# A four-layer graph kernel on eight cores: moments a place later, neighbours and square root elsewhere, a second set of sums and banks

## The chip, the cores and the metric

The kernel runs on the 8 cores of one Trainium2 chip, each core on 16 of the 128 graphs, with no traffic between them. A core has five engines, each with its own instruction stream, which meet at semaphores: PE (TensorE, matrix products), DVE (VectorE), ACT (ScalarE), POOL (GpSimd) and SP (SyncE, which issues most DMAs). The time is device microseconds of the slowest core; the median of three runs before is 478.3 us (477.75 to 479.01).

## The reference

The input is 128 graphs of 64 nodes with 128 features, and a 64 x 64 adjacency for each. Four layers follow, and behind each the input is added and every node is normed to mean 0 and deviation 1.

- Layer 0, two rounds: for each pair (i, j) of a graph `relu(Wi h_i + Wj h_j + b1)`, weighted with the adjacency and summed over j, times W2, added to h.
- Layer 1, attention: scores `relu(p_i + q_j) . a2` for each pair, masked where the adjacency is 0, softmax over j, the weighted sum of the neighbours' linear map, plus the node's own, relu.
- Layer 2: for each pair `relu(hi_i + hj_j + b1) W2`, a layer norm over the features of each pair, then the sum weighted with the adjacency.
- Layer 3: neighbours gathered with the normed adjacency (self loops added), a linear map, relu.

## The kernel before

A core holds its 16 graphs as 8 units of two graphs, in two groups of four units. The program writes out by hand the order of every engine; nothing is scheduled. Its parts follow each other in time:

**Layer 0, steps 0 to 15** (two rounds of 8 units; up to 157 us). In a step, PE spreads a unit's rows over 1024 pair columns in PSUM (L410), eight times, in places k = 0 to 3 with two halves b each. DVE takes each of these with a maximum into SBUF, `near_form` (L608), and PE sums them with the adjacency as weights, `near_weigh` (L457). ACT copies the sums out (L559); POOL picks the own block, builds the base that they are added to (`near_base`: two to four operations into `f_sums`) and adds the new x (`near_join`, L681). Most steps are ring steps: they use three PSUM banks, and POOL and ACT take one of the eight pieces off DVE. The last two steps of a part use two banks, since the third is by then used by the next layer's linear part. DVE takes the statistics of a finished unit (`near_stats`, L616), aggregates them per group (`norm_var`, L768), ACT takes the square root (`norm_std`, L773) and DVE its reciprocal (`norm_rstd`, L779); ACT then scales x into the next layer's input (L794). The last ring step of layer 0 is 13; its statistic is that of unit step 11.

**Layer 1, attention** (157 to about 228 us). A group has 16 tiles of 2048 pairs, scored at 16 positions. DVE forms most of them (`l1_form`, L876); POOL forms five in group 0 and six in group 1 (`l1_pool_form`, L888), and ACT does their relu (L893), at the positions in `POOL_POS`. PE scores a tile with 4 matmuls (`l1_score`, L905). When all 16 are scored, DVE masks and takes maxima (`l1_top` L950, `l1_cut` L959), ACT the exponential (L965), DVE the sums, POOL the weights (L976). PE turns the weights (L983), ACT copies them into blocks (L993), PE combines them with the neighbours (`l1_combine`, L1015), DVE takes the result with its statistics (`l1_take`, L1024). The neighbours `hn` are turned by PE with 32 small transposes (`l1_neighbours_pe`, L336) and copied by ACT (L1006). Group 0's combination runs inside group 1's positions. The last positions of group 1 are scored between the first tiles of layer 2.

**Layer 2, the deviation of each pair** (218 to about 386 us), in 32 tiles of the same kind: DVE forms (`l2_form`, L1057), a relu by ACT (L1075) or, for the tiles in `CLIPPED_BY_DVE`, a clip by DVE (L1063); PE multiplies in two halves of one bank each (`l2_product`, L1092), ACT squares (L1099), PE sums the squares (`l2_mean`, L1111).

**Layer 2, the weighted sum, steps 16 to 23**, the same steps as in layer 0 with the adjacency over the deviation as weights (ring steps 19 to 21), and **layer 3** behind and between the last of them, in three groups of 4, 2 and 2 units: ACT stages (L1152), PE gathers (L1170), ACT copies (L1177), PE maps (L1184), DVE scales (L1193), adds (`l3_take`, L1203) and takes statistics, then roots as above, and the result is scaled by DVE and ACT in turn (L1212, L1218) and sent off by SP.

Two rules of the order matter here. An engine runs its stream strictly in order, so a wait holds up all that stands behind it on that engine. And a buffer is freed by its last reader's semaphore: there are four pair buffers and two of POOL's tiles (`pool_tile`, which also holds layer 2's squares).

Of the kernel before, what the change touches and what calls it, by code (L numbers as in the profile page):

```python
# [18 lines left out]
ALU = mybir.AluOpType  # L19
# [41 lines left out]
POOL_POS = ((4, 6, 9, 12, 14), (1, 3, 6, 8, 11, 13))  # L61
# [5 lines left out]
CLIPPED_BY_DVE = tuple(range(2, NG * TILES, 2))  # L67
# [115 lines left out]
def program(nc, out, x_nodes, x_feats, adj_cross, adj_diag, adj_nodes_d, adj_rows_d,  # L183
# [12 lines left out]
    with ctx:  # L196
# [53 lines left out]
        f_sums = sb("f_sums", [P, 3, D])  # L250
# [24 lines left out]
        s_t = sb("s_t", [P, CH])  # L275
        y = x0
# [37 lines left out]
        l3 = sems("l3", "staged xs_in gathered gathered_out o_filled o_sum x_new y_dve y_act")  # L314
# [303 lines left out]
        def near_stats_by(v, s, k):  # L618

            first, last_ring = (NEAR_L0, NEAR - 3) if l2b(s) else (NU, NEAR_L0 - 3)  # L620
            if near_ring(s):
                at = s - 3 if k == 0 and near_ring(s - 1) else s - 2 if (s, k) == (last_ring, 3) else -1
            else:
                at = s - 2 if k == 2 else -1
            if at >= first:
                near_stats(v, at)
# [46 lines left out]
        def near_total(s):  # L673

            return f_sums[:, 0 if l2b(s) else 2, :]
# [46 lines left out]

        def near_finish(g_eng, s):
            near_base(g_eng, s)
            near_join(g_eng, nc.gpsimd, s)
# [91 lines left out]
        def l1_lin_pe(pe, g, j):  # L817
# [3 lines left out]
            else:  # L821
                mat, src = ((WSELF, flat_xt(xt1, g)), (WNB, flat_xt(xt1, g)), (A1I, hs[:, g, :]), (A1J, hn[:, :]))[j - 1]
# [3 lines left out]
        def l1_lin_act(act, g, j):  # L826
            act.wait_ge(l1["lin_filled"], 5 * g + j + 1)
            if j == 2:
                after(act, l1["n_filled"], g)
# [7 lines left out]
            else:  # L837
                dst, bias = ((hs[:, g, :], C_BSELF), (hn[:, :], C_BNB), (p1[:, g, :], C_A1B))[j - 1]
# [156 lines left out]
        def l1_neighbours_pe(pe, g):  # L995
# [4 lines left out]
            for n in range(GU):  # L1000
                m = for_both_parities(wide[1][:, 2 * n * D:2 * (n + 1) * D], hn[:, n * P:(n + 1) * P], ident[:, :])
# [64 lines left out]
        def l2_relu(act, tile):  # L1066
            slot = forms[:, form_slot("l2", tile), :]
            if tile == 0:
                act.wait_ge(l2["formed"], 1)
                nc.scalar.activation(slot[:, 0:2 * CH], slot[:, 0:2 * CH], ACT.Relu).then_inc(l2["relued"], 1)  # L1070
                act.wait_ge(l2["formed"], 2)
                nc.scalar.activation(slot[:, 2 * CH:4 * CH], slot[:, 2 * CH:4 * CH], ACT.Relu).then_inc(l2["relued"], 1)
            else:
# [708 lines left out]
```

## Time and profile before

| | us |
|---|---|
| timed runs, median (lowest to highest) | 478.3 (477.75 to 479.01) |
| profiled execution | 478.75 |
| its span on the slowest core, 7 (other cores) | 475.9 (472.6 to 474.6) |
| busy: PE, DVE, ACT, POOL | 429.3, 386.8, 263.9, 229.1 |

The profiled execution's time holds its span and 2.85 us around it. Busy time of PE is the sum of its matmuls with their pipeline; 90% of the span means that PE sets the pace in most stretches, not in each. The page's line of the granted PE clock (tenths of full speed, 40 slices of 11.9 us) shows 9 nearly everywhere, 7 in the slices from 154.7 and from 190.4, and 5 in the last.

### The profile page before, as it was taken

How to read it: one execution, taken by the hardware profiler on the slowest of the kernel's cores; microseconds unless marked ns; L12 is line 12 of the kernel's file. 1: busy time of each engine (PE TensorE's matmuls, PEld its weight loads, DVE VectorE, ACT ScalarE, POOL GpSimd, SP SyncE). 2: the span in 40 equal slices, each digit the busy share in tenths (PEclk: the TensorE clock that was granted, in tenths of full speed). 3: DMA queues.
4: the chain of work that ended last, by engine and by line, in shares of the span. 5: the costliest groups of instructions: out<-in, count | busy, mean ns of one | idle time of the engine just before them, and what ended most of it. 6: DMA issues, size and time to landing. Idle time of an engine off the chain costs nothing.

```text
span 475.9 us, 7181 instructions; the slowest of 8 cores (472.6 to 475.9 us)
## 1 busy us (share of the span) xinstructions
PE 429.3 (90%) x2578; PEld 156.7 (33%) x2578; DVE 386.8 (81%) x394; ACT 263.9 (55%) x473; POOL 229.1 (48%) x317
## 2 busy tenths in 40 slices
PE   3789999999979799788999899999999998998882
PEld 2233333333322242223233333333333233332331
DVE  5899999999998988879799461887544489998886
ACT  3157665555643367677586486677666633453323
POOL 2678888888962778890041000001033015798451
PEclk9999999999999799799999999999999999999995
DMA  3740000000000000000000000000000000000001
GB/s 101 210 121 12 15 11 12 15 10 17 11 9 1 1 1 1 1 0 1 0 1 0 0 1 1 1 1 0 0 3 12 3 10 10 9 12 14 1 1 44
DMA packets 12489, 8.05 MB, mean 17 GB/s; under 512 B 10272, under 2 KB 11296, under 8 KB 12456
## 3 DMA queue, kind: packets, MB, share of 16 engines
q1 hardware_dynamic: 11672, 6.20, 5.0%
q0 software_dynamic: 352, 1.08, 0.7%
q8 instruction: 20, 0.33, 0.3%
q10 hardware_dynamic: 432, 0.33, 0.3%
q14 instruction: 13, 0.11, 0.1%
HBM read 4.72 MB, written 0.52 MB: 11 GB/s over the span
## 4 chain that ended last, share of the span: by engine, by line
PE 62%; POOL 11%; DVE 10%; ACT 7%; issue 5%; DMA 3%; SPq 1%; POOLq 0%; ACTq 0%; DVEq 0%
PE wide L1092 21%; PE sums_b L457 12%; DVE pairs L608 5%; PE wide L410 5%; PE sums_b L1111 3%; PE side L1111 3%; POOL pool_tile L888 3%; PE side L410 2%; POOL pool_tile L432 2%; DMA spread<-parts 2%; PE sums_b L905 2%; PE side L905 2%; ACT pool_tile L1099 2%; PE misc L376 1%; DVE pairs L876 1%
## 5 line engine op out<-in xcount | busy, mean ns | idle before, releaser
L608 DVE TENSOR_TENSOR pairs<-wide,c_neg 128x1024 f32<-128x1024 f32 x130 | 153.9, 1215 | 7.6 <-PE wide L410 6.3
L1092 PE MATMUL wide<-pairs,w 128*128 128x512 f32 x256 | 121.3, 608 | 1.3 <-ACT pairs L1075 1.3
L457 PE MATMUL sums_b<-pairs,windows 128*32 128x512 f32 x768 | 102.3, 605 | 0.9 <-DVE pairs L608 0.7
L1057 DVE TENSOR_TENSOR pairs<-p,q 128x2048 f32<-128x2048 f32 (+1 forms) x33 | 73.5, 2245 | 34.6 <-PE wide L1092 24.6
L1099 ACT ACTIVATE pool_tile<-wide,cols 128x1024 f32<-128x1024 f32 x64 | 71.0, 1114 | 39.6 <-PE wide L1092 39.0
L608 DVE TENSOR_TENSOR pairs<-side,c_neg 128x1024 f32<-128x1024 f32 x46 | 56.1, 1219 | 17.5 <-PE side L410 17.3
L1092 PEld LDWEIGHTS wide<-pairs,w 128*128 128x128 f32 x256 | 45.0, 189 | 69.4 <-issue 64.1
L410 PE MATMUL wide<-spread,sel 64*128 64x512 bf16 x280 | 52.1, 391 | 8.0 <-DVE pairs L608 7.2
L559 ACT ACTIVATE r_sb<-sums_b,block_of 128x128 f32<-128x128 f32 x92 | 26.2, 368 | 40.6 <-PE sums_b L457 40.6
L432 POOL TENSOR_TENSOR pool_tile<-pool_tile,c_pos 128x1024 f32<-128x1024 f32 x16 | 37.9, 2368 | 15.3 <-ACT pool_tile L422 15.3
L876 DVE TENSOR_TENSOR pairs<-p,wide 128x2048 f32<-128x2048 f32 x19 | 42.3, 2278 | 1.0 <-ACT wide L846 1.0
L888 POOL TENSOR_TENSOR pool_tile<-p,q 128x2048 f32<-128x2048 f32 x11 | 39.7, 3622 | 6.0 <-PE side L905 5.1
L1134 POOL TENSOR_TENSOR weights<-inv_rows,adj_rows 128x512 f32<-128x512 f32 x2 | 2.6, 1288 | 79.8 <-DVE inv_rows L1128 79.8
L641 POOL TENSOR_TENSOR a_full<-a_sb,rows 128x128 f32<-128x128 f32 x23 | 14.4, 625 | 54.3 <-ACT a_sb L533 54.2
L1075 ACT ACTIVATE pairs<-pairs 128x2048 f32<-128x2048 f32 x16 | 30.4, 1902 | 1.2 <-DVE pairs L1057 1.2
L566 ACT COPY rt_sb<-misc 128x128 f32<-128x128 f32 x24 | 6.3, 264 | 43.7 <-PE misc L474 43.7
L410 PEld LDWEIGHTS wide<-spread,sel 64*128 64x128 bf16 x280 | 12.4, 94 | 54.1 <-DVE pairs L608 37.0
L653 POOL TENSOR_TENSOR r_half<-r_sb 128x256 f32<-128x256 f32 x23 | 16.8, 729 | 23.2 <-issue 21.9
L457 PEld LDWEIGHTS sums_b<-pairs,windows 128*32 128x32 f32 x768 | 15.6, 108 | 32.9 <-issue 24.5
L410 PE MATMUL side<-spread,sel 64*128 64x512 bf16 x104 | 20.5, 392 | 5.7 <-DMA spread<-parts 3.8
L893 ACT ACTIVATE pool_tile<-pool_tile 128x2048 f32<-128x2048 f32 x11 | 21.0, 1908 | 3.5 <-POOL pool_tile L888 3.5
L1063 DVE TENSOR_SCALAR pairs<-pairs 128x2048 f32<-128x2048 f32 x15 | 20.4, 1363 | 0.5
(199 smaller groups left out, 577.5 us busy)
## 6 DMA issues: line engine op xcount, KB each, us to landing
spread<-parts SPq DMA_DIRECT2D x142, 16.0 KB
w<-in_mats SPq DMA_DIRECT2D x1, 768.0 KB, 11.3
rows<-in_row_pack SPq DMA_DIRECT2D x1, 640.0 KB, 7.8
adj_rows<-in_adj_rows_d POOLq DMA_DIRECT2D x1, 512.0 KB, 5.2
adj_loops<-in_adj_diag POOLq DMA_DIRECT2D x1, 512.0 KB, 5.8
x<-in_x_nodes SPq DMA_DIRECT2D x1, 512.0 KB, 9.0
x_t<-in_x_feats SPq DMA_DIRECT2D x1, 384.0 KB, 7.1
adj_blocks<-in_adj_cross SPq DMA_DIRECT2D x1, 320.0 KB, 6.7
```

The lines of the kernel that those rows point to most:

```text
L410: m = nc.tensor.matmul(near_bank(n)[:, h * CH:(h + 1) * CH], sel[of_half, b, :], spread[of_half, s % 2, k * CH:(k + 1) * CH], start=True, ...
L432: nc.gpsimd.tensor_tensor(at, at, c_pos[:, s % 4].unsqueeze(2).to_broadcast([P, 2, 4, D]), ALU.add) \
L457: m = nc.tensor.matmul(near_sums[32 * q:32 * q + 32, :], windows[:, s % 4, q, 32 * k:32 * k + 32], pairs[:, pairs_slot(s, k), at * CH:(at ...
L559: m = nc.scalar.activation(r_sb[:, e, :], near_sums[:, e * D:(e + 1) * D], ACT.Copy, scale=block_of[:, e:e + 1])
L608: nc.vector.tensor_tensor(pairs[:, pairs_slot(s, k), b * 2 * CH:(b + 1) * 2 * CH].rearrange("p (h i d) -> p h i d", h=2, d=D), near_bank(n ...
L876: nc.vector.tensor_tensor(tile_out(forms[:, form_slot("l1", g, n), :]), a, c, ALU.max).then_inc(l1["formed"], 1)
L888: nc.gpsimd.tensor_tensor(tile_out(pool_tile[:, m % 2, :]), a, c, ALU.subtract).then_inc(l1["pooled"], 1)
L1057: nc.vector.tensor_tensor(out_of[:, rows_of], a[:, rows_of], c[:, rows_of], ALU.add) \
L1075: nc.scalar.activation(slot, slot, ACT.Relu).then_inc(l2["relued"], 1)
L1092: m = nc.tensor.matmul(wide[h][:, c * CH:(c + 1) * CH], w[:, W2C, :], forms[:, form_slot("l2", tile), (2 * h + c) * CH:(2 * h + c + 1) * C ...
L1099: nc.scalar.activation(squares[:, tile % 2, h, :], wide[h][:, :], ACT.Square, bias=cols[:, C_B2C:C_B2C + 1]) \
L1111: m = nc.tensor.matmul(scores[g][32 * q:32 * q + 32, :], window_mean[:, 31 - t:63 - t], squares[:, tile % 2, q // 2, (q % 2) * CH:(q % 2 + ...
```

## The change

Four pieces, in both ring parts, in the attention part and in the last layer:

- The statistic that stood at the end of the last ring step (place k = 3), and the four aggregations with it, stand behind the first place (k = 0) of the next step. ACT's square root of that group moves behind its copy of the sums. `f_sums` has two sets, by the step's parity; a base waits for the x of the step before the previous one; POOL computes both last bases ahead of the last addition.
- In the attention part, group 1's neighbours have a buffer of their own (`s_t`), and PE's transposes move: group 0's from position 5 of group 0 to position 0 of group 1, group 1's from position 12 to position 6. The turned weights come one position earlier, group 1's second linear piece (positions 7, before 8 and 9) too, and POOL's fourth tile goes to position 7. Position 13 is scored between the halves of layer 2's tile 0. A square root of a one, whose result nobody reads, stands ahead of the third relu of group 1 on ACT, and its table load ahead of it.
- Tile 1 of layer 2 is clipped by DVE. ACT's two half relus of tile 0 stand around the last relu of layer 1.
- In layer 3 the last group has banks (`wide[0]`, `wide[1]`) and columns of its own, DVE's norm of that group comes ahead of the sum of group 0, and DVE's share of the results of groups 0 and 1 goes to POOL.

```diff
-POOL_POS = ((4, 6, 9, 12, 14), (1, 3, 6, 8, 11, 13))
+POOL_POS = ((4, 6, 9, 12, 14), (1, 3, 6, 7, 11, 13))
...
-CLIPPED_BY_DVE = tuple(range(2, NG * TILES, 2))
+CLIPPED_BY_DVE = (1,) + tuple(range(2, NG * TILES, 2))
...
-            first, last_ring = (NEAR_L0, NEAR - 3) if l2b(s) else (NU, NEAR_L0 - 3)
-            if near_ring(s):
-                at = s - 3 if k == 0 and near_ring(s - 1) else s - 2 if (s, k) == (last_ring, 3) else -1
+            first = NEAR_L0 if l2b(s) else NU
+            if k == 0 and near_ring(s - 1):
+                at = s - 3
...
-            scaled, biased, base = (f_sums[:, k, :] for k in range(3))
-            after(g_eng, near["x_new"], s)
+            scaled, biased, base = (f_sums[:, s % 2, k, :] for k in range(3))
+            after(g_eng, near["x_new"], s - 1)
...
+            if tile == 0:
+                act.wait_ge(l1["scored"], scored_after(1, LATE_POS[0] - 1))
             nc.scalar.activation(squares[:, tile % 2, h, :], wide[h][:, :], ACT.Square, bias=cols[:, C_B2C:C_B2C + 1]) \
...
+            bank = wide[0] if g == 2 else sums_a
             for n, u in enumerate(L3_GROUPS[g]):
                 pe.wait_ge(l3["staged"], u + 1)
-                m = nc.tensor.matmul(sums_a[:, n * P:(n + 1) * P], xd[:, u, :], adj_loops[:, u, :], start=True, stop=True)
+                m = nc.tensor.matmul(bank[:, n * P:(n + 1) * P], xd[:, u, :], adj_loops[:, u, :], start=True, stop=True)
...
-            near_finish(g_eng, NEAR_L0 - 2)
+            near_base(g_eng, NEAR_L0 - 2)
             near_base(g_eng, NEAR_L0 - 1)
+            near_join(g_eng, nc.gpsimd, NEAR_L0 - 2)
...
-                    if (s, k) == (NU + GU + 1, 3):
+                    if (s, k) == (NU + GU + 2, 0):
                         norm_var(v, 0, 0)
...
-                if s == NU + GU + 2:
-                    norm_std(act, 0, 0)
                 near_copy_side(act, s)
                 if s == NU + GU + 3:
                     l1_lin_act(act, 0, 2)
                 near_act_sums(act, s)
+                if s == NU + GU + 2:
+                    norm_std(act, 0, 0)
...
+            nc.scalar.activation(sqrt_of_one[:, :], ones[:, :], ACT.Sqrt).then_inc(table_in, 1)
             l1_relu(act, 1, 2)
...
             for tile in range(NG * TILES):
                 l2_product(pe, tile, 0)
                 if tile > 0:
                     l2_mean(pe, tile - 1)
+                else:
+                    l1_score(pe, 1, LATE_POS[0] - 1)
```

How the streams change at three places. PE in the attention part, group 1, before: `window_a2` rows are scored positions, `weights` the transposes of the weights, `hn` the neighbours' transposes, `wide<-pairs,w` the products of layer 2 (the rows of the combination stand between these two pieces).

```order
L905 MATMUL sums_b<-pairs,window_a2 32x512 x4
L905 MATMUL sums_b<-pool_tile,window_a2 32x512 x4
L905 MATMUL sums_b<-pairs,window_a2 32x512 x4
L983 MATMUL misc<-ident,weights 128x128 x4
L905 MATMUL sums_b<-pool_tile,window_a2 32x512 x4
```

And now, the same place:

```order
L901 MATMUL sums_b<-pairs,window_a2 32x512 x4
L338 MATMUL wide1<-ident,hn 64x128 x16
L901 MATMUL sums_b<-pool_tile,window_a2 32x512 x4
L979 MATMUL misc<-ident,weights 128x128 x4
L901 MATMUL sums_b<-pairs,window_a2 32x512 x4
L901 MATMUL sums_b<-pool_tile,window_a2 32x512 x4
```

The transposes of the neighbours (`hn`) have come in behind position 0, and those of the weights stand one position earlier. PE at the end of that group and the first tiles of layer 2, before:

```order
L905 MATMUL sums_b<-pairs,window_a2 32x512 x4
L905 MATMUL sums_b<-pool_tile,window_a2 32x512 x4
L905 MATMUL sums_b<-pairs,window_a2 32x512 x4
L336 MATMUL wide1<-ident,hn 64x128 x16
L905 MATMUL sums_b<-pool_tile,window_a2 32x512 x4
L1092 MATMUL wide0<-pairs,w 128x512 x2
L1092 MATMUL wide1<-pairs,w 128x512 x2
L1092 MATMUL wide0<-pairs,w 128x512 x2
L1111 MATMUL side<-pool_tile,window_mean 32x512 x4
L1092 MATMUL wide1<-pairs,w 128x512 x2
```

And now:

```order
L901 MATMUL sums_b<-pairs,window_a2 32x512 x12
L901 MATMUL sums_b<-pool_tile,window_a2 32x512 x4
L901 MATMUL sums_b<-pairs,window_a2 32x512 x4
L1087 MATMUL wide0<-pairs,w 128x512 x2
L901 MATMUL sums_b<-pool_tile,window_a2 32x512 x4
L1087 MATMUL wide1<-pairs,w 128x512 x2
L1087 MATMUL wide0<-pairs,w 128x512 x2
L1108 MATMUL side<-pool_tile,window_mean 32x512 x4
L1087 MATMUL wide1<-pairs,w 128x512 x2
```

The neighbours' transposes are gone from here (they stand ahead of the linear part), and the pooled position has moved between the halves of tile 0. DVE around the last norm of layer 2, before (`agg` is the scaled layer 3, `x<-agg` its sum):

```order
L1193 SCALAR_TENSOR_TENSOR agg<-side,node,rows 128x128 x4
L687 TENSOR_TENSOR x<-misc,f_sums 128x128
L616 BN_STATS halves<-x 128x6 x2
L768 BN_AGGR mean_var<-halves 128x2 x2
L1203 SCALAR_TENSOR_TENSOR x<-agg,xs3 128x512
L1207 BN_STATS halves<-x 128x6 x4
L779 RECIPROCAL node<-std 128x2
L781 SCALAR_TENSOR_TENSOR node<-mean_var,node 128x2
```

And now:

```order
L618 BN_STATS halves<-x 128x6
L1203 SCALAR_TENSOR_TENSOR agg<-side,node,rows 128x128 x4
L689 TENSOR_TENSOR x<-misc,f_sums 128x128
L618 BN_STATS halves<-x 128x6
L766 BN_AGGR mean_var<-halves 128x2 x2
L777 RECIPROCAL node<-std 128x2
L779 SCALAR_TENSOR_TENSOR node<-mean_var,node 128x2
L785 TENSOR_TENSOR node<-node 128x2 x2
L1213 SCALAR_TENSOR_TENSOR x<-agg,xs3 128x512
L1217 BN_STATS halves<-x 128x6 x4
```

The reciprocal of the last group stands ahead of the sum of group 0 and its four statistics, and one statistic ahead of the scaling.

## Rows read from the trace of the kernel before

**Rows 1.** Page, part 5 (costliest groups): DVE's pair form; busy, mean ns, idle before

```profile
L608 DVE TENSOR_TENSOR pairs<-wide,c_neg 128x1024 f32<-128x1024 f32 x130 | 153.9, 1215 | 7.6 <-PE wide L410 6.3
```

**Rows 2.** Timeline, layer 0's ring end: start, duration, operation, [idle before <-releaser]

```profile
133.90 0.29 DVE L616 BATCH_NORM_STATS2 halves<-x 128x6 f32<-128x128 f32 x1 [0.56 <-POOL x L681]
...
137.22 1.14 ACT L559 ACTIVATE r_sb<-sums_b,block_of 128x128 f32<-128x128 f32 x4 [2.29 <-PE sums_b L457]
...
139.02 0.17 DVE L779 RECIPROCAL node<-std 128x4 f32<-128x4 f32 x1
```

**Rows 3.** Timeline, layer 2's ring end: PE's spread, DVE's statistic

```profile
436.06 0.39 PE L410 MATMUL wide<-spread,sel 64*128 64x512 bf16 x2
...
436.55 0.29 DVE L616 BATCH_NORM_STATS2 halves<-x 128x6 f32<-128x128 f32 x1 [1.32 <-POOL x L681]
```

**Rows 4.** Timeline, attention part, end of group 0

```profile
171.21 1.91 ACT L893 ACTIVATE pool_tile<-pool_tile 128x2048 f32<-128x2048 f32 x1
...
172.35 1.97 PE L336 MATMUL wide<-ident,hn 128*64 128x128 f32 x32
...
188.46 0.70 DVE L950 TENSOR_TENSOR side<-side,mask 128x512 f32<-128x512 f32 x1 [1.50 <-PE side L905]
```

**Rows 5.** Timeline, attention part, group 1

```profile
193.85 1.94 PE L905 MATMUL sums_b<-pool_tile,window_a 128*32 128x512 f32 x8 [4.11 <-ACT pool_tile L893]
...
194.45 1.04 POOL L976 TENSOR_TENSOR weights<-score_c,row_inv 128x512 f32<-128x512 f32 x1 [0.29 <-DVE row_inv L971]
...
203.11 0.69 DVE L1024 SCALAR_TENSOR_TENSOR x<-wide,xs 128x512 f32<-128x512 f32 x1 [2.19 <-PE wide L1017]
...
205.63 1.28 ACT L773 ACT_TABLE_LOAD   x1
206.24 7.20 POOL L888 TENSOR_TENSOR pool_tile<-p,q 128x2048 f32<-128x2048 f32 x2
...
207.22 0.18 DVE L779 RECIPROCAL node<-std 128x4 f32<-128x4 f32 x1 [2.09 <-ACT std L773]
...
209.43 0.63 PE L803 MATMUL side<-ident,xs 128*128 128x128 f32 x4 [1.93 <-ACT xs L794]
```

**Rows 6.** Timeline, PE, first tiles of layer 2's part

```profile
218.50 3.70 PE L1092 MATMUL wide<-pairs,w 128*128 128x512 f32 x8
...
223.49 1.98 PE L1092 MATMUL wide<-pairs,w 128*128 128x512 f32 x4 [1.28 <-ACT pairs L1075]
...
228.31 1.07 PE L905 MATMUL sums_b<-pairs,window_a 128*32 128x512 f32 x8
```

**Rows 7.** Line L1063 (duration ns min/median/max), and the timeline, POOL

```profile
L1063 DVE TENSOR_SCALAR pairs<-pairs x15: 1226/1227/3275, 223.1 to 359.5; 128x2048 f32<-128x2048 f32 x15
...
244.79 2.98 POOL L976 TENSOR_TENSOR weights<-score_c,row_inv 128x512 f32<-128x512 f32 x1 [31.35 <-DVE row_inv L971]
```

**Rows 8.** Windows, core 7: length, busy (instructions) by engine, PEclk, DMA share, GB/s

```profile
162.00:168.00 6.00, 6.00 (x28) 2.33 (x32) 4.51 (x3) 2.07 (x2) 6.00 (x2) 0.50 0.00 0
...
193.00:199.00 6.00, 5.15 (x24) 1.51 (x28) 5.96 (x6) 3.11 (x4) 5.30 (x3) 0.50 0.01 3
```

**Rows 9.** Windows, core 2

```profile
162.00:168.00 6.00, 4.70 (x79) 2.16 (x78) 5.93 (x9) 2.75 (x5) 5.87 (x3) 1.00 0.01 3
```

**Rows 10.** Timeline, last layer, DVE and ACT

```profile
463.47 0.29 DVE L687 TENSOR_TENSOR x<-misc,f_sums 128x128 f32<-128x128 f32 x1 [0.57 <-POOL f_sums L700]
...
464.47 0.29 ACT L773 ACTIVATE std<-mean_var,cols 128x2 f32<-128x2 f32 x1 [1.13 <-DVE mean_var L768]
...
465.84 0.15 DVE L779 RECIPROCAL node<-std 128x2 f32<-128x2 f32 x1
...
468.55 0.60 DVE L1212 TENSOR_SCALAR x<-x,node 128x128 f32<-128x128 f32 x2
...
470.05 0.61 DVE L1193 SCALAR_TENSOR_TENSOR agg<-side,node,rows 128x128 f32<-128x128 f32 x2 [0.90 <-PE side L1184]
...
472.15 0.17 DVE L779 RECIPROCAL node<-std 128x2 f32<-128x2 f32 x1 [0.23 <-ACT std L773]
```

More of the change, by code:

```diff
@@ L275, in program @@
         s_t = sb("s_t", [P, CH])
+        hn_of = (hn, s_t)
+        sqrt_of_one = sb("sqrt_of_one", [P, 1])
         y = x0
@@ L1067, in l2_relu, with l2_relu_half @@
             slot = forms[:, form_slot("l2", tile), :]
[L1068 to L1073, printed above, removed]
-                act.wait_ge(l2["formed"], tile + 2)
-                nc.scalar.activation(slot, slot, ACT.Relu).then_inc(l2["relued"], 1)
+            act.wait_ge(l2["formed"], tile + 2)
+            nc.scalar.activation(slot, slot, ACT.Relu).then_inc(l2["relued"], 1)
+        def l2_relu_half(act, h):
+            half = forms[:, form_slot("l2", 0), 2 * h * CH:2 * (h + 1) * CH]
+            act.wait_ge(l2["formed"], h + 1)
+            nc.scalar.activation(half, half, ACT.Relu).then_inc(l2["relued"], 1)
         def l2_product(pe, tile, h):
@@ L1174, in l3_copy @@
             act.wait_ge(l3["gathered"], g + 1)
-            after(act, l3["o_filled"], g)
-            width = P * len(L3_GROUPS[g])
-            nc.scalar.copy(s_t[:, 0:width], sums_a[:, 0:width]).then_inc(l3["gathered_out"], 1)
+            if g == 1:
+                act.wait_ge(l3["o_filled"], 1)
+            width, at = P * len(L3_GROUPS[g]), P * l3_at(g)
+            bank = wide[0] if g == 2 else sums_a
+            nc.scalar.copy(s_t[:, at:at + width], bank[:, 0:width]).then_inc(l3["gathered_out"], 1)
         def l3_output(pe, g):
@@ L1181, in l3_output @@
             pe.wait_ge(l2["sum_out"], NG)
-            after(pe, l3["o_sum"], L3_GROUPS[g].start)
+            if g == 1:
+                pe.wait_ge(l3["o_sum"], L3_GROUPS[g].start)
+            bank = wide[1] if g == 2 else proj
             for n in range(len(L3_GROUPS[g])):
-                m = nc.tensor.matmul(proj[:, n * D:(n + 1) * D], s_t[:, n * P:(n + 1) * P], w[:, L3T, :],
+                at = l3_at(g) + n
+                m = nc.tensor.matmul(bank[:, n * D:(n + 1) * D], s_t[:, at * P:(at + 1) * P], w[:, L3T, :],
                                      start=True, stop=True)
@@ L1266, in _ @@
                 near_sp(sp, s)
-            for g, of_group in enumerate(L3_GROUPS):
-                sp.wait_ge(l3["y_dve"], of_group.stop // 2)
-                sp.wait_ge(l3["y_act"], of_group.stop // 2)
+            for g in range(len(L3_GROUPS)):
+                if g == 2:
+                    sp.wait_ge(l3["y_dve"], 1)
+                else:
+                    sp.wait_ge(l3["y_pool"], 2 + g)
+                sp.wait_ge(l3["y_act"], 2 + g)
                 sp.dma_start(out[:, norm_group(3, g), :], y[:, norm_group(3, g), :]).then_inc(out_done, 16)
@@ L1516, in _ @@
             l1_relu(act, 0, 4)
-            l1_neighbours_act(act, 0)
             l1_copy_c(act, 1)
@@ L1654, in _ @@
             l1_score_c(pe, 1)
-            for pos in range(LATE_POS[0]):
+            for pos in range(LATE_POS[0] - 1):
                 l1_score(pe, 1, pos)
-                if pos == 2:
+                if pos == 0:
+                    l1_neighbours_pe(pe, 0)
+                if pos == 1:
                     pe.wait_ge(l1["c_out"], 2)
```

75 lines of the change are left out of this document (40 added, 35 removed).

## The prediction

> **What bounds the kernel now.** I read the cores first: core 7 has the longest span, 475.9 us of a chip where the shortest is 472.6. Its execution took 478.75 us, 2.85 us more than its span and 0.45 above the median of the timed runs (478.3). On the page PE is the busiest engine, DVE the next, and DVE's costliest line is the pair form of 1.215 us [rows 1]. Shares say little about single places, so I followed the chain of waits in order of time and opened the timeline where it leaves PE. It does so in four places, and the reader is to see in each who ends the wait. At 133.90 and at 436.55 DVE sits idle for x, which POOL adds last in its step [rows 2, 3]. Between 171 and 224 the attention part hands the chain from POOL to ACT to PE and back [rows 4 to 6]. After 463 everything is a string of short DVE and ACT operations [rows 10]. Between 230 and 400 the chain is mostly PE in its own order and then, up to 436, POOL in its ring steps, so what is gained at 224 should last; the change leaves both as they are.
>
> **The two moments.** The statistics of the last ring step, with their four aggregations, go behind the next step's first two forms (place k = 0). At the first place DVE loses its idle 0.56 us [rows 2]. The x that it waited for is then two forms old. ACT takes the square root behind the copy of the sums instead of ahead of it. That copy lasts 1.14 us at 137.22; it waits for PE, which waits for DVE's forms, so it also moves up, by about 1.1, to end at 137.25. The root needs 0.3 more (as at 464.47 [rows 10]), and DVE's reciprocal, at 139.02 before, wants it at 138.5. A slack of 0.9 us covers the new order; without it, DVE and with it the staging behind would wait. Gain 0.5. At the second place the idle time is 1.32 [rows 3]. The first form can start at once, but the second one's spread leaves PE only at 436.06 + 0.39, while the first form ends at 435.23 + 1.215 [rows 1]: with the signal, a gap of 0.1 to 0.2. So 1.32 becomes 1.0 to 1.15, and I take 1.0. The bounds are 0 for both (DVE waits for PE instead) and 1.9 (all of 0.56 and 1.32).
>
> **POOL's sums.** With two sets, the base of the part's last step is computed while the one before still waits for its output. This only fills idle POOL time; at the end it takes POOL out of DVE's 0.57 us wait at 463.47 [rows 10], of which 0.25 remains for PE. It is counted in the tail.
>
> **The attention part, by its milestones.** PE's 1.97 us of neighbour transposes leave group 0 [rows 4]. The position behind them now waits for ACT's relu, which ends at 171.21 + 1.91 = 173.12, instead of for the transposes, which ended at 174.32. From there ACT's relus and copies of the linear part take over as limit: followed through the timeline, only 0.35 of the 1.2 reaches the last position, and I bound it by 0 and 1.2: the mask at 188.46 starts at 188.1.
>
> In group 1 the position at 193.85 waits 4.11 us for ACT, and PE comes back at half clock: 5.15 us of its work between 193 and 199 ran at 0.50, which is 1.2 GHz [rows 5, 8]. Now the transposes stand in that gap and leave some 2.2 us of it, so I take the clock as kept; the same work then costs 2.6 less. But the weights are finished by POOL only at 194.45 - 0.35 + 1.04 = 195.1, and the transposes of the weights now stand one position earlier, so PE idles about 0.6. The combined result, which DVE waited for until 203.11, comes at 203.11 - 0.35 - 2.6 + 0.6 = 200.8; I take 200.9. The new place costs ACT a copy between two relus; it lies beside PE's position and POOL's weights, and the copy of the blocks that it delays still ends just before PE asks for it.
>
> The standard deviation follows the fourth relu. POOL's forms (7.20 for two, the last ending at 213.44 [rows 5]) and that relu move up by 1.25, limited by POOL's own chain. The table load of 1.28 at 205.63 [rows 5] goes ahead, into ACT's idle time. So the reciprocal at 207.22, where DVE sat 2.09, comes at 204.65. The first matmul of layer 2's linear part, at 209.43, follows at 206.9, the same 2.55 earlier.
>
> From there to the first product it was 9.07 (209.43 to 218.50 [rows 5, 6]). Now 1.97 of transposes are out of it and one position more, 0.95, is in: 8.0, so the product starts at 214.9. Between its halves stands the pooled position, 1.0 long. Its relu is behind POOL's last form, now ending at 212.25, and behind a half-tile relu that is done at 214.15; it ends 1.91 later, at 216.05, and PE asks for it at 216.8. Both halves (3.70) and the position end at 219.6, against 222.2 before. Then PE waited for ACT's relu of tile 1 until 223.49 (1.28 of it idle). DVE clips that tile instead: 1.23 [rows 7], done by 218. So tile 1 starts at 219.6, 3.9 us earlier, and the late position at 228.31 does the same.
>
> What DVE pays for the clip comes out at tile 3, whose form it starts 1.3 us after PE has freed the buffer; ACT's relu and square then end about when PE wants them. Also, layer 2's first form reads two buffers of SBUF and now starts at 211.85, while POOL's last form runs to 212.25. How such a pair goes is seen later: POOL's weights take 2.98 instead of 1.04, and the longest clip 3.275 instead of 1.227 [rows 5, 7]. So the loss has bounds of 0 and 2.0. I take 0.3, close to the 0.4 of overlap. The attention part gives 3.6.
>
> The Trainium skill, page "SBUF — State Buffer", section "Who interferes with whom", says that a DVE instruction with two SBUF inputs and a GpSimd instruction that reads SBUF lock each other out for a whole instruction. The rows just named agree. By it alone the form would wait 0.4, and the sum below would be smaller by 0.1.
>
> **The tail.** DVE's reciprocal at 465.84 [rows 10] stood behind the sum of group 0 and its four statistics. Now it follows the root, which ended at 464.76 and comes 0.45 earlier (0.25 of POOL's wait, 0.2 for one statistic taken ahead of it): 464.3, so 1.5 earlier, and with it the staging of the last group. Its gather, copy and output then deliver at 468.5 what DVE waited for until 470.05. But DVE does the same pieces of groups 0 and 1 first; before it reached its result operations at 468.55, and an aggregation of 0.25 is added: 468.8, so 1.25 is left. Its results (0.60 for two) go to POOL, which is idle; the single one of group 1 stood ahead of the last group's: 0.3 more. The wait of 0.23 for the last root is filled by the other group's reciprocals. POOL's staging now runs beside the sum that reads two SBUF buffers: minus 0.25. The own banks of the last group bring nothing alone, since its gather waited for staging. Gain 1.5, bounds 0.5 (only results and root) and 1.8.
>
> **Sum.** 0.5 + 1.0 + 3.6 + 1.5 = 6.6 us of 478.75, 472.15 for an execution like the profiled one. Against the median of the timed runs, 478.3, it is 471.7.
>
> **Rivals.**
> The clock falls in the shorter gap as well. For it: around 160 PE waits twice in short gaps for DVE's first forms, and in the 6 us from 162 on core 7 ran at 0.50 [rows 8] and core 2 at 1.00 [rows 9]; so short gaps go either way, and the slowest core sets the time. Against it: 2.2 us is half of 4.11. Then PE's positions after 193.5 run at half clock for a while, but part lies in the 0.6 us wait: 0.85 lost, 472.5.
> The Trainium skill, page "TensorE: Matmul & The Clock Gate", section "What's actually happening", says that the gate's watch runs freely and isn't set anew by the kernel's start. Cores that differ over the same gap agree with that; nothing above needs it.
>
> A moved wait takes the place of the old one: at both rings DVE waits for PE's spread or for the root, and 0.5 and 1.0 are gone; or the tail gives nothing, which costs the same. Against it stand the slacks worked out above. 473.2.
>
> The attention part's gain is given back in the tile loop: if the loop's first stalls (DVE's mask and maximum of group 1, ACT's exponential) were set by something that doesn't move, 0.5 + 1.0 + 1.5 = 3.0 is left: 475.3. Against it: these start from PE's positions, which move. The change doing nothing of what it says, within 1.4 us of 478.3, would need this and the rival before it.
>
> Slower: PE's work is spread thinner from 188 to 218, with gaps of 2.2, 0.6 and 1.4 us, and its clock could stay low through all of it. Each us of PE work there costs one more at 0.50. Of its 30 us less these gaps, 5.15 ran slow before; the gain is eaten from 2.6 + 6.6 us of extra cost on, so from some 9 us of work at half clock, and at 11 it is 480. Against it: after 199 the clock came back under the same work.
>
> **Chances.** Forecast 0.56 (its own range 470.2 to 472.4), clock in the gap 0.17, a moved wait or no tail 0.11, attention part given back 0.08, no change 0.04, slower 0.04. A measurement of this kernel tells 0.3% (1.4 us) from no change. All but the last two lie below that: faster 0.92, same 0.04, slower 0.04. The range takes the first three, with the bounds of the moments and of the tail: 469.8 to 474.5.
>
> **What would show it.** Right: no idle time for POOL's x before DVE's statistics; root's wait ahead of both reciprocals under 0.2; a granted clock near 1.00 from 193 to 199; take about 12.8 us behind the mask (14.65 before); a clip between the first two forms and no idle PE before tile 1's product; the last scale about 1.3 earlier from the end of the last step's sums. Wrong: PE waiting at the pooled position between the halves of tile 0, PE idle before tile 3, or DVE waiting for PE where it waited for POOL.

## The result and the profile after

The changed kernel takes 471.24 us (median; 469.98 to 471.58), 0.9846 of the time before (95% interval 0.9828 to 0.9864). The forecast was 471.7, in a range from 469.8 to 474.5. The profiled execution took 471.49 us; its span is 469.7 on core 7, again the slowest, and 465.7 to 468.6 on the others. Now and then an execution of any of these kernels, the one before included, takes 6 to 12% longer with a lower granted clock on the cores of one die; all times and ratios here leave such executions out.

Page of the changed kernel: busy time by engine, then the granted clock of PE in 40 slices of 11.7 us.

```profile
PE 427.6 (91%) x2578; PEld 156.5 (33%) x2578; DVE 387.7 (83%) x392; ACT 262.2 (56%) x473; POOL 230.8 (49%) x320
...
PEclk9999999999997999999999999999999999999995
```

Busy times hardly moved (PE 429.3 before, DVE 386.8): the gain is idle time. The two 7s of before (slices from 154.7 and 190.4 us) are gone; a new one begins at 140.9.

Timeline of core 7, layer 0's ring end (rows as in [rows 2]; the line numbers are those of the changed kernel):

```profile
135.49 0.28 DVE L618 BATCH_NORM_STATS2 halves<-x 128x6 f32<-128x128 f32 x1
135.95 1.14 ACT L561 ACTIVATE r_sb<-sums_b,block_of 128x128 f32<-128x128 f32 x4 [3.00 <-PE sums_b L459]
136.97 0.31 ACT L771 ACTIVATE std<-mean_var,cols 128x4 f32<-128x4 f32 x1
138.34 0.17 DVE L777 RECIPROCAL node<-std 128x4 f32<-128x4 f32 x1
140.76 0.63 PE L801 MATMUL side<-ident,xs 128*128 128x128 f32 x4 [1.70 <-ACT xs L792]
```

The statistic has no idle time in front of it, the root stands behind the copy, and the reciprocal does not wait. The last row is new to the argument: PE waits 1.70 for the staged x, where it waited 1.33 before. The reader should keep it in mind.

Timeline of core 7, attention part (answers to [rows 4 to 6]):

```profile
188.84 0.70 DVE L946 TENSOR_TENSOR side<-side,mask 128x512 f32<-128x512 f32 x1 [0.84 <-PE side L901]
...
194.23 1.06 PE L901 MATMUL sums_b<-pool_tile,window_a 128*32 128x512 f32 x8 [2.22 <-ACT pool_tile L889]
...
196.01 0.63 PE L979 MATMUL misc<-ident,weights 128*128 128x128 f32 x4 [0.71 <-POOL weights L972]
...
197.63 1.28 ACT L1544 ACT_TABLE_LOAD   x1
...
201.68 0.69 DVE L1020 SCALAR_TENSOR_TENSOR x<-wide,xs 128x512 f32<-128x512 f32 x1 [0.39 <-PE wide L1013]
...
205.29 0.18 DVE L777 RECIPROCAL node<-std 128x4 f32<-128x4 f32 x1 [1.59 <-ACT std L771]
205.59 7.27 POOL L884 TENSOR_TENSOR pool_tile<-p,q 128x2048 f32<-128x2048 f32 x2
...
212.23 5.04 DVE L1053 TENSOR_TENSOR pairs<-p,q 128x1024 f32<-128x1024 f32 x3
...
217.31 1.06 PE L901 MATMUL sums_b<-pool_tile,window_a 128*32 128x512 f32 x8
217.31 1.23 DVE L1059 TENSOR_SCALAR pairs<-pairs 128x2048 f32<-128x2048 f32 x1
218.31 3.70 PE L1087 MATMUL wide<-pairs,w 128*128 128x512 f32 x8
...
231.98 0.69 DVE L946 TENSOR_TENSOR sums_b<-sums_b,mask 128x512 f32<-128x512 f32 x1
```

PE's wait of 4.11 is 2.22, no longer with half clock behind it on this core; the table load stands in idle time; tile 1's product (second half of the 3.70 from 218.31) waits for nothing; and group 1's mask, which waited 1.16 for PE before, does not wait.

Timeline of core 7, the tail (answers to [rows 10]):

```profile
459.70 0.17 DVE L777 RECIPROCAL node<-std 128x2 f32<-128x2 f32 x1 [0.36 <-ACT std L771]
...
464.11 0.58 DVE L1203 SCALAR_TENSOR_TENSOR agg<-wide,node,rows 128x128 f32<-128x128 f32 x2
464.13 0.88 POOL L1228 TENSOR_SCALAR x<-x,node 128x128 f32<-128x128 f32 x2 [2.59 <-DVE node L779]
...
466.92 0.35 DVE L1222 TENSOR_SCALAR x<-x,node 128x128 f32<-128x128 f32 x1
```

Stretch by stretch on core 7, each from one operation's start to the next:

| stretch | before | after | change | forecast |
|---|---|---|---|---|
| up to layer 0's reciprocal | 139.02 | 138.34 | -0.68 | -0.5 |
| to group 1's reciprocal of the same norm (at 172.25 after) | 32.20 | 33.91 | +1.71 | 0 |
| to group 0's mask | 17.24 | 16.59 | -0.65 | -0.35 |
| to the reciprocal behind the take | 18.76 | 16.45 | -2.31 | -2.2 |
| to group 1's mask | 28.12 | 26.69 | -1.43 | -1.05 |
| to layer 2's reciprocal | 206.34 | 205.05 | -1.29 | -1.0 |
| to the last step's sums (DVE) | 18.13 | 18.00 | -0.13 | 0 |
| to the end of the last result | 13.74 | 12.24 | -1.50 | -1.5 |

(-1.05 is the forecast's 1.35 for tile 1 less its 0.3 for the locked form.) Seven stretches are as forecast or better. The first of them depends on when a core's work began (137.5 to 139.3 on the eight cores before, 137.0 to 138.8 after), but the middles of the eight differ by the same 0.7. The second stretch is a loss that the forecast does not have. Its clock, in windows of the changed kernel (length; busy time and count of PE, PEld, DVE, ACT, POOL; then PEclk): core 7, and behind it core 4, where nothing is lost (30.75 for the stretch).

```profile
138.00:150.00 12.00, 10.30 (x47) 3.35 (x40) 7.43 (x10) 3.19 (x7) 2.33 (x5) 0.72 0.01 1
...
138.00:150.00 12.00, 10.31 (x62) 3.50 (x64) 10.01 (x11) 5.66 (x14) 2.19 (x5) 1.00 0.00 1
```

PE is busy equally long on both, but does 47 instructions on one and 62 on the other, where the clock did not fall to its lower level for part of the time. Core 2 lost the same 3.16 us there; core 3 lost 1.7 in a later fall (0.50 from 162 to 168 us), as core 7 did before [rows 8]. None of the eight cores of before falls between 138 and 150. On cores without any fall the stretch took 30.54 before and takes 30.75 now, so 0.2 of the first moment's gain is given back there. So one question was open from the start: is the forecast right because its terms are, or did a missed loss and an undersized gain cancel?

### The profile page after: what moved, and what is told of

It reads as the page before. It is cut to its first block, busy times and chain, and to the rows that moved or that the text cites. A ratio compares the mean times of both kernels' runs of the same rounds, so it can differ in the third digit from the quotient of the medians.

```text
span 469.7 us, 7181 instructions; the slowest of 8 cores (465.7 to 469.7 us)
## 1 busy us (share of the span) xinstructions
PE 427.6 (91%) x2578; PEld 156.5 (33%) x2578; DVE 387.7 (83%) x392; ACT 262.2 (56%) x473; POOL 230.8 (49%) x320
## 4 chain that ended last, share of the span: by engine, by line
PE 62%; DVE 16%; POOL 8%; ACT 5%; issue 5%; DMA 2%; ACTq 0%; POOLq 0%; DVEq 0%
PE wide L1087 22%; PE sums_b L459 12%; DVE pairs L610 9%; PE wide L412 6%; PE sums_b L1108 3%; PE side L1108 3%; POOL pool_tile L884 3%; DVE pairs L872 2%; PE side L412 2%; PE sums_b L901 2%; POOL pool_tile L434 2%; PE side L806 1%; PE misc L378 1%; DMA rows<-in_row_pack 1%; ACT pool_tile L1096 1%
## 5 line engine op out<-in xcount | busy, mean ns | idle before, releaser
L459 PE MATMUL sums_b<-pairs,windows 128*32 128x512 f32 x768 | 103.8, 614 | 0.7 <-DVE pairs L610 0.7
L568 ACT COPY rt_sb<-misc 128x128 f32<-128x128 f32 x24 | 6.4, 265 | 43.4 <-PE misc L476 43.4
L1065 ACT ACTIVATE pairs<-pairs 128x2048 f32<-128x2048 f32 x15 | 28.5, 1903 | 2.6 <-DVE pairs L1053 2.6
L1059 DVE TENSOR_SCALAR pairs<-pairs 128x2048 f32<-128x2048 f32 x16 | 21.7, 1355 | 0.5
```

Source lines behind the costliest of these rows:

```text
L459: m = nc.tensor.matmul(near_sums[32 * q:32 * q + 32, :], windows[:, s % 4, q, 32 * k:32 * k + 32], pairs[:, pairs_slot(s, k), at * CH:(at ...
L1065: nc.scalar.activation(slot, slot, ACT.Relu).then_inc(l2["relued"], 1)
```

## The experiments

Since the time is that of the slowest core, and clock falls differ from core to core, the table gives beside the time the middle of all cores' spans over all timed executions, and the mean of each execution's slowest span. The last column counts cores of the profile with a granted clock under 0.95 between 138 and 150 us. The experiments ran in three groups, each with the kernel before beside it; its median was 478.1 to 478.3 in all three, and each ratio is to the runs of its own group.

| kernel | time | ratio to before (95%) | middle core | slowest core | cores, 138 to 150 |
|---|---|---|---|---|---|
| before | 478.13 | 1 | 474.4 | 476.1 | 0 |
| changed | 471.24 | 0.9846 (0.9828 to 0.9864) | 466.8 | 469.0 | 2 |
| e1 attention alone | 473.78 | 0.9911 (0.9896 to 0.9926) | 470.2 | 471.7 | 0 |
| e2 moments alone | 477.5 | 0.9988 (0.9976 to 1.0001) | 472.4 | 475.5 | 1 |
| e3 last layer alone | 477.69 | 0.9983 (0.9972 to 0.9993) | 473.2 | 475.0 | 0 |
| e4 neighbours back | 472.94 | 0.9894 (0.9877 to 0.991) | 468.2 | 471.0 | 2 |
| e5 gather later | 470.02 | 0.9828 (0.9807 to 0.985) | 465.9 | 468.3 | 1 |
| e6 filler | 469.5 | 0.9818 (0.9797 to 0.984) | 466.9 | 467.9 | 0 |
| e7 one bank | 470.81 | 0.9831 (0.9807 to 0.9855) | 466.9 | 468.5 | 1 |
| e8 ACT clips tile 1 | 471.8 | 0.986 (0.984 to 0.9879) | 468.1 | 469.8 | 1 |
| e9 no early table | 472.53 | 0.986 (0.9837 to 0.9883) | 468.1 | 470.8 | 3 |
| e10 fillers | 469.29 | 0.9817 (0.9797 to 0.9837) | 466.4 | 467.7 | 0 |
| e11 fillers and gather | 467.87 | 0.9786 (0.9767 to 0.9805) | 465.4 | 466.3 | 0 |
| e12 before with fillers | 478.65 | 1.0016 (1.0004 to 1.0027) | 475.4 | 477.1 | 0 |

**e1, attention alone.** The kernel before with the hunks on neighbours, table, positions and tile 1.

> The kernel before with the attention part of the change alone. Theory (the prediction's sum, pieces that add up): 3.6 us less than before, 474.7; from group 0's mask to group 1's mask 43.1 to 43.3 us on cores whose clock does not fall behind the mask (46.0 to 48.0 before, 43.1 to 43.5 in seven cores of the changed kernel), reciprocal to mask 16.6 (17.24 before). Rival (the clock only moves its fall to another place): 1.0 to 1.5 us less, about 477, with the mean granted clock of the span no higher than before. Second rival (the attention part needs the earlier moments): less than 2.5 us.

4.4 us less. From group 1's reciprocal to group 0's mask it takes 16.58 to 16.60 on all cores, from mask to mask 43.2 to 43.5 on six and 44.7 to 44.8 on cores 2 and 5, where the clock fell lowest behind the mask (0.51 and 0.59 from 192 to 198 us; 0.72 or 1.00 on the others). The first theory holds, with more than its 3.6.

**e2, moments alone.** The kernel before with the two sets of `f_sums`, the moved statistics and the moved root.

```diff
-                    if (s, k) == (NU + GU + 1, 3):
+                    if (s, k) == (NU + GU + 2, 0):
                         norm_var(v, 0, 0)
```

> The kernel before with the pieces on the two ring ends alone (POOL's sums a step ahead in two sets, moments a place later, ScalarE's root behind its sums). Theory: 1.5 us less, 476.8: DVE no longer waits 0.56 and 1.32 us for POOL's x; both reciprocals 0.5 and 1.0 us earlier. The trace of the changed kernel reads more at the second end (group 1's mask to the reciprocal 205.1 for 206.36), which would make it 1.9 less, 476.4. Rival: the gain of the first end is lost to the clock, which falls right behind it on two cores of the changed kernel (granted 0.72 from 138 to 150 us; 33.9 for 30.75 us from there to the next reciprocal): then 477.5 to 479.

The middle core gains 2.0 us, the slowest 0.6, and the time follows the slowest. In the profile that is core 3, 476.2 us where the others have 470.7 to 473.4: 34.0 us from reciprocal to reciprocal, with this row in its windows.

```profile
138.00:150.00 12.00, 10.09 (x52) 3.64 (x52) 9.02 (x11) 3.58 (x10) 3.05 (x6) 0.86 0.00 1
```

The rival holds in part. Core 3 falls here (0.86) and a second time from 162 to 174 us (0.72), where cores of the kernel before fall too. On the five other cores with 0.86 between 138 and 150 and no second fall (in e4, e5, e7 and e9) the stretch takes 32.3 to 32.4, 1.6 over 30.75, so about half of core 3's 3.25 belongs to the ring's end. In eleven of the twelve timed executions the slowest core's mean granted clock is 0.007 to 0.015 below the middle of the eight: the clock sets it apart, but at which place it fell there is not recorded. One such core is enough.

**e3, last layer alone.**

> The kernel before with the last layer's pieces alone (own banks for the third group, results of the first two groups on POOL, VectorE's order). Theory: 1.5 us less, 476.8; from the last step's masked sums to the last result 12.25 us (13.74 before). Rival: part of it only comes because the joined moments of the ring's end are earlier: under 0.8 us less.

1.2 us less on the middle core, 1.1 on the slowest, 0.4 by the medians. From the last step's sums to the last result it takes 12.56 us, so 1.18 of the 1.50 come alone. By the time the rival's figure came (under 0.8), by the trace most of the theory's. The rest needs POOL's earlier base, which e2 has and which gives 0.3 there: here DVE still waits for it (core 2).

```profile
461.41 0.29 DVE L687 TENSOR_TENSOR x<-misc,f_sums 128x128 f32<-128x128 f32 x1 [0.56 <-POOL f_sums L700]
```

The three parts' gains on the middle core, 4.2 + 2.0 + 1.2 = 7.4, make the whole (7.6); by the medians they make 5.4 of 6.9.

**e4, neighbours back.** The changed kernel with one edit on PE and its counterpart on ACT.

```diff
                 if pos == 5:
                     pe.wait_ge(l1["c_out"], 1)
+                    l1_neighbours_pe(pe, 0)
...
-                if pos == 0:
-                    l1_neighbours_pe(pe, 0)
```

> The changed kernel with group 0's neighbours back at position 5 of group 0 on TensorE and ScalarE. Theory (these neighbours make the gap in which the clock falls): TensorE idles 4 us again ahead of group 1's position 1, the clock falls right behind it (granted 0.5 to 0.9 from 193 to 199 us) on all eight cores as before, mask to mask 45.5 to 47; 2.5 to 3.3 us slower than the changed kernel, about 474. Rival (the fall is not set by that gap but by what ran before): only the order's 0.7 to 1.2 us are lost, about 472.2, and mask to mask stays under 44.5 on most cores.

PE idles 4.11 again, and all eight cores fall behind it (0.57 to 0.81 in the 6 us from 192). Even so mask to mask is 43.4 to 44.4 us and the time 1.7 above the changed kernel: the clock does what the theory says, the figures are nearer to the rival's. On the middle core 1.4 is lost, 0.66 of it ahead of the mask (17.24 again). So the wider gap makes the fall come on every core, but it is not needed for one: with the gap of 2.2 us 29 of 56 cores fall there (the changed kernel, e1, e5 to e9), with fillers in it none of 16 (e10, e11). And the fall is worth much less than 2.6 us at the end. e9 and e12 show why.

**e9, no early table.** The line with `sqrt_of_one` on ACT is left out.

> The changed kernel without ScalarE's root of one, so that the table of the root is loaded at the moments of group 0 of the attention layer as before. Theory: the load (1.28 us in the trace) stands behind the aggregate again, and VectorE's reciprocal waits 2.4 to 2.9 us for the root where it waits 1.59; from there to the second layer's first form the path is ScalarE's, so 0.8 to 1.3 us slower, about 472.3. Rival: ScalarE is idle ahead of the root by that much and VectorE's forms fill the wait: within 0.3 us.

Core 1, ACT's and DVE's rows:

```profile
198.83 1.91 ACT L889 ACTIVATE pool_tile<-pool_tile 128x2048 f32<-128x2048 f32 x1 [1.67 <-POOL pool_tile L884]
200.76 1.28 ACT L771 ACT_TABLE_LOAD   x1
202.06 0.27 ACT L771 ACTIVATE std<-wide,cols 128x4 f32<-128x4 f32 x1
...
202.35 0.18 DVE L777 RECIPROCAL node<-std 128x4 f32<-128x4 f32 x1 [2.88 <-ACT std L771]
```

Mask to reciprocal is 17.74 on six cores, 1.29 more than with the early load (16.45), the middle core loses 1.3: the first theory. The reader sees the chain that ends last here: POOL's form, ACT's relu, load, root. The take on DVE starts 4.9 us before the reciprocal. The time alone says less, since its four executions spread from 471.13 to 475.14: in the profiled one, the longest, cores 0 and 2 fell at the ring's end and once more from 210 to 216 us. The Trainium skill, page "ScalarE: Activation LUTs", section "What ACT_TABLE_LOAD costs", puts a switch at 1.28 us of load and 1.38 of drain; the load agrees to the digit, the drain does not show here, since the root starts 0.02 behind the load, and the path lost 1.29.

**e12, before with fillers.** Products that nobody reads are put into PE's waits of the kernel before.

```diff
+        def filler(pe, bank, count):
+            for _ in range(count):
+                nc.tensor.matmul(bank, ident[:, :], w[:, 2:6, :].rearrange("p m d -> p (m d)"), start=True, stop=True)
...
+                if pos == 1:
+                    pe.wait_ge(l1["lin_out"], 5 * NG)
+                    filler(pe, proj, 6)
                 l1_score(pe, 1, pos)
```

> The kernel before with multiplications that nobody reads in its own waits: two in the 1.32 us of the ring's end, two each ahead of the first two positions, six in the 4.11 us ahead of group 1's position 1. Nothing else is changed. Theory: the clock's fall behind that wait (granted 0.50 to 0.96 from 193 to 199 us on all eight cores of the profile before) is what the prediction put at 2.6 us for its slowest core; with the wait filled no core falls there, mask to mask is 44 to 44.5 us (46.0 to 48.0), the time 1.5 to 2.6 us less, 475.7 to 476.8. Rival: the clock falls all the same or a place later, 478.

The clock holds at 1.00 on all eight cores from 120 to 204 us, and the time is not lower but 0.5 higher. Core 4:

```profile
188.90 5.42 PE L998 MATMUL side<-w,ident 128*128 128x512 f32 x12
194.25 1.06 PE L905 MATMUL sums_b<-pool_tile,window_a 128*32 128x512 f32 x8
...
195.42 7.20 POOL L888 TENSOR_TENSOR pool_tile<-p,q 128x2048 f32<-128x2048 f32 x2 [0.70 <-PE sums_b L905]
...
200.94 0.69 DVE L1029 SCALAR_TENSOR_TENSOR x<-wide,xs 128x512 f32<-128x512 f32 x1 [0.80 <-PE wide L1022]
...
202.66 1.91 ACT L893 ACTIVATE pool_tile<-pool_tile 128x2048 f32<-128x2048 f32 x1 [1.67 <-POOL pool_tile L888]
204.59 1.28 ACT L773 ACT_TABLE_LOAD   x1
...
206.18 0.18 DVE L779 RECIPROCAL node<-std 128x4 f32<-128x4 f32 x1 [3.22 <-ACT std L773]
```

I had sized the filler wrongly: one product takes 0.9 us, six 5.42 in a wait of 4.11, so the position behind starts 1.2 later, and POOL, which waits for it, 0.3. Despite that the take comes 13.25 behind the mask (13.4 to 14.65 on the cores of before). But the reciprocal comes at 18.5, where before had 17.9 to 18.8: it waits 3.22 for the chain of POOL, relu, load and root. So in the kernel before a kept clock alone could not have brought 2.6: it ends in DVE's wait for that root. With POOL's 0.3 taken off, 18.2 is left, the 18.19 that three of before's cores have; on core 7 the fall had cost about 0.6. Three cores (one in before's profile) fell later, between 204 and 216 us, and lost 1.7 there, which raises the slowest core. That the too long filler made these falls was not tried.

**e8, ACT clips tile 1.** Tile 1 is taken out of `CLIPPED_BY_DVE`, its relu stands behind the first square.

> The changed kernel with tile 1 of the third layer clipped by ScalarE again, behind its first square of tile 0. Theory: the product of tile 1 waits for it again (1.28 us before): mask to mask 44.2 us for 43.15, the time 0.8 to 1.2 us above the changed kernel, about 472.2. Rival: VectorE is relieved of 1.23 us and its forms come earlier, so that what TensorE loses at tile 1 is made up before group 1's mask: within 0.3 us.

PE waits again for that tile on all cores (here core 0), and group 1's mask follows 28.03 us behind the reciprocal instead of 26.69:

```profile
217.56 1.98 PE L1087 MATMUL wide<-pairs,w 128*128 128x512 f32 x4 [1.18 <-ACT pairs L1065]
```

1.34 in the stretch, 1.3 on the middle core, 0.6 by the medians (0.8 to 1.2 expected): the theory holds in the trace, and nothing is made up before the mask.

**e7, one bank.** `l3_at` returns 0, and group 2 uses the old banks with the old waits.

> The changed kernel with the last layer's third group in the same banks and rows as the first two, as before; VectorE's order and POOL's results stay. Theory of the prediction (own banks bring nothing by themselves): within 0.3 us of the changed kernel, 471.2; from the last step's masked sums to the last result 12.25 us on undisturbed cores. Rival: the copy, the product and the scale of the third group wait for the second group's take again: 0.5 to 1.0 us slower.

Sums to last result 12.23 us (12.24), time 470.81: the own banks bring nothing, as the prediction had it.

**e6, filler.** Two products of e12's kind in the 1.70 us wait of the ring's end.

> The changed kernel with two multiplications of 128x512 that nobody reads, on TensorE, in its wait of 1.69 us for the first staged group of the attention layer (about 138.2 us). Theory: in the kernels with the earlier moments TensorE idles 0.73 and 1.69 us within 4 us there, and the clock falls right behind it (138 to 150 us) on some cores: 5 of 24 in the three profiles with the earlier moments, none of 24 in the three without. With the filler no core shows less than 1.00 there, no core lies 3 us behind the others at the next reciprocal, and the slowest core comes nearer to the median one: about 470. Rival: the fall only comes elsewhere (158 to 168, 192 to 199 us): 471.2, no change. Third: the filler delays the turn behind it by up to 0.5 us: 471.7.

No core falls between 138 and 150. Over all profiles of kernels with the moved moments, 11 of 56 cores fell there without this filler and 0 of 24 with it (e6, e10, e11); with the old moments 0 of 24 (before, e1, e3). The middle core stays at 466.9, the slowest comes from 469.0 to 467.9, and the time is 1.7 below the changed kernel, though the two intervals still overlap a little. What moved is visible on PE (core 4, the kernel before and then the changed one):

```profile
136.03 0.39 PE L410 MATMUL wide<-spread,sel 64*128 64x512 bf16 x2 [1.51 <-DVE pairs L608]
...
141.48 0.63 PE L803 MATMUL side<-ident,xs 128*128 128x128 f32 x4 [1.32 <-ACT xs L794]
```

```profile
136.47 0.39 PE L412 MATMUL wide<-spread,sel 64*128 64x512 bf16 x2 [0.73 <-DVE pairs L610]
...
139.86 0.63 PE L801 MATMUL side<-ident,xs 128*128 128x128 f32 x4 [1.69 <-ACT xs L792]
```

Before, the two longest waits there began 5.6 us apart (134.5 and 140.2); now they begin 2.4 apart, and on some cores the clock falls behind the second. That the second wait takes part is shown, since filling it ends the falls. Whether it is the nearness of the two or the second's greater length (1.69 for 1.32) was not tried.

**e10, fillers in four waits,** two products each ahead of the attention layer's first two positions and three behind group 0's neighbours as well.

> The changed kernel with multiplications that nobody reads in four waits of TensorE: two in the 1.69 us of the ring's end (as in e6_filler), two each ahead of the attention layer's first two positions (waits of 1.39 and 1.13 us), three behind group 0's neighbours (2.21 us). Theory: idle TensorE is what lets the clock fall from 138 to 200 us; with these waits filled no core shows less than 0.95 there, all eight lie within 2 us of each other, and the time is 467.5 to 469 (e6_filler, with one of the four: 469.5). Rival: the fall is not set by these waits, at least one core in four still shows 0.5 to 0.9 between 156 and 198 us, and the time stays at 469.5 to 471. Third: the fillers delay the sums behind them, over 471.

All eight cores show 1.00 in every stretch of 6 us from 138 to 222 us, and their spans lie within 2.0 us. So the clock did what the theory says, but the time, 469.29, is hardly below e6's and above the 469 that the theory allowed. Three things stand against the gain: the fillers overrun their waits (reciprocal to reciprocal 30.90 for 30.75, mask to reciprocal 16.53 for 16.45); a fall behind group 1's gap costs little at the end; and what is left of the spread is there from the start (layer 0's reciprocal lies between 136.98 and 139.01 on the eight cores). How the remainder divides among them stays open.

**e5, gather later,** and **e11, with the fillers.** In both kernels the last layer's first gather stands in PE's queue ahead of a spread and waits for ACT. Changed kernel, core 7:

```profile
442.27 1.55 PE L1173 MATMUL side<-adj_loops,xs 128*128 128x128 f32 x8 [0.84 <-ACT xs L1149]
...
444.18 7.21 DVE L610 TENSOR_TENSOR pairs<-wide,c_neg 128x1024 f32<-128x1024 f32 x6 [1.74 <-PE wide L412]
```

```diff
-                    if (s, k) == (NEAR - 2, 3):
+                    if (s, k) == (NEAR - 1, 0):
                         l3_gather(pe, 0)
```

> The changed kernel with the last layer's first gather one quarter of a ring step later on TensorE. Theory: in both kernels it stands in TensorE's queue ahead of the next spread and waits there 0.84 us for ScalarE's staged x, so that VectorE idles 1.74 us for that spread; moved behind it, VectorE idles under 0.4 there, from the reciprocal to the last step's masked sums 16.5 us (18.0), and the time is 1.2 to 1.6 us below the changed kernel, about 469.9. Rival: TensorE has no idle time behind it and gives back what it gains: 0 to 0.8 us less.

> The same with the last layer's first gather a quarter of a ring step later as well. Both gains are in different stages and add up: 1.2 us below e10_fillers, 466.3 to 468 if the clock holds, 468.3 to 469.8 if not.

In e11 DVE's six forms run without the wait (core 7; a wait of 0.41 for a spread follows behind them):

```profile
437.39 7.05 DVE L610 TENSOR_TENSOR pairs<-wide,c_neg 128x1024 f32<-128x1024 f32 x6
...
440.38 1.16 PE L1178 MATMUL side<-adj_loops,xs 128*128 128x128 f32 x8
```

From the reciprocal to the last sums it takes 16.73 us for 18.00, within 0.01 on every core: 1.27 of the 1.74, so the theory, at the low end. e5 is 1.2 faster than the changed kernel. e11 is 1.4 faster than e10, where 1.2 was expected, and 3.4 faster than the changed kernel; its interval lies clear of that one's. It is the fastest version here, and with two edits that are none of the change's.

## Why the prediction was right, and where it was not

The time was right to half a us, and for most of it by its own terms: the moments' waits are gone and the reciprocals behind them wait for no root; the reciprocal of the attention part comes 2.31 earlier (2.2), made of the early table (1.29, e9), of POOL's and ACT's earlier tiles (the 0.45 left) and, on core 7, of the clock (0.57, against the 18.19 of three cores of before); the stretch to group 1's mask gives 1.43, of which 1.34 hangs on DVE's clip of tile 1 (e8); the tail 1.50 (1.5), and its own banks nothing (e7). None of its signs of being wrong came on any core: PE has no idle time at the pooled position, at tile 1 or at tile 3, and DVE none in front of the two statistics.

Mis-sized: the 0.35 that was to reach group 0's mask is 0.66, on all cores (e4 loses it again). The second moment is 1.29 + 0.13 and not 1.0: the gap of 0.1 to 0.2 that the forecast kept for PE's spread did not come. The first form of layer 2 took 0.48 longer (three forms 5.04, 4.56 before), with POOL's last form still running for 0.6, where the forecast took 0.3. That agrees with the lock of the Trainium skill's page "SBUF — State Buffer", section "Who interferes with whom". Of the two rows that the prediction sets beside that rule, only the weights are such a pair; the clip has one input in SBUF. None of the 0.48 reached the time: PE goes from its positions to tile 0 without idling, and the stretch gave the 1.35 that the forecast had before it took 0.3 off, and 0.08 more. Of the tail's 1.5, 0.3 belongs to POOL's earlier base. The low end of the range, 469.8, does not follow from the bounds that the prediction names for it, which give 471.0 (0.4 and 0.3 less); it needs those of the first mask and of the locked form as well.

Two steps failed. "I take the clock as kept": it held on core 7 and three more, but cores 0, 1 and 4 show 0.8 from 192 to 198 us and core 5 0.53, with mask to reciprocal 17.95 for 16.46. So the first rival came true on half of the cores, at 0.2 to 1.5 us. The "2.6 less" was no gain at the end either: the reciprocal hung on POOL's forms, which the prediction worked out one paragraph later, and there the clock hardly counts (e12).

The other failure was not seen at all: with the moved moments PE's two waits at the ring's end stand closer and the second is longer, and on about one core in five the clock falls right there, which costs 1.6 or 3.2 us. That is one reason why the moments, worth 2.0 us on the middle core, bring 0.6 alone (e2).

That the sum still came out is in part luck. On core 7 the seven other stretches gave 7.99 us, 1.39 more than the 6.6 forecast, and the unseen loss (+1.71 against before, whose core 7 had lost 1.66 at 158 to 168) took that back; the middle core gained 7.6. Of 7.26 us between the two profiled executions, 6.2 are the spans, and 1.1 lies outside them (2.85 before, 1.79 after), which no term priced.

## What to carry to other kernels

When the slowest of many cores sets the time, work out each term on a core that nothing disturbs, and ask separately what makes one core in eight slower: a rarely falling clock can take most of a gain that seven cores have. When a wait on the busiest engine is removed or moved, look at which waits of that engine have grown or now stand close together, also well behind the edit. And before a faster stretch is counted, find the parallel chain that ends at the same place: here it was POOL, relu, table and root, not the matmuls.

## What the runs showed of the hardware

PE's granted clock fell behind waits as short as 0.73 and 1.70 us, beginning 2.4 us apart, on 11 of 56 cores, behind a wait of 2.2 on 29 of 56, and behind a wait of 4.11 on all 32 cores of four profiles (before, e2, e3 and e4). With products that nobody reads in these waits it held there on every core: in the 1.70 on 24 (e6, e10, e11), in the 2.2 on 16 (e10, e11), in the 4.11 on 8 (e12). The Trainium skill, page "TensorE: Matmul & The Clock Gate", section "What's actually happening", says that the watch behind the gate runs freely; that cores with the same program and the same waits differ (0.72 and 1.00 in the two rows above) agrees with it. Kept at the ring's end alone (e6), the clock was worth about 1.1 us on the slowest core and nothing on the middle one.
